# Attention's last frame: two steps without second scores moved to the third frame, side work spread over other steps

## The diff under test

The switch of the lag from six to eight steps now comes at step 38, so steps 38 and 39 (the third frame's sixth and seventh, counted from zero) have no second scores, and steps 48 and 49 have. In the last frame (`dd == DUOS`) the side pieces take other steps: statistics a step behind the add, `invert` and `spread` two steps later and the outputs one step later; of the last odd output two of four parts and a gate come in the drain's first step. Fillers are seven in that frame instead of six. The computation is the same.

```diff
--- before.py
+++ after.py
@@ -48,7 +48,7 @@
 MROW = 3 * HR
 LAG, LATE_LAG = 6, 8
 PAIRS = B * H // 2
-LIGHT = PAIRS - 16
+LIGHT = 38
 STEPS = PAIRS + LATE_LAG + 2
 ROW = D + 3
 RING = 4
@@ -706,10 +706,21 @@
                 elif r == 4 and odd > 0:
                     gate(odd)
                 if dd > DUOS:
-                    if r in (4, 5):
+                    if r == 0:
+                        gate(odd - 1)
+                        out_part(odd, 2)
+                        out_part(odd, 3)
+                    elif r in (4, 5):
                         out_part(even, 2 * r - 8)
                         out_part(even, 2 * r - 7)
                     elif r == 8:
+                        turn_rows(even)
+                elif dd == DUOS:
+                    if r in (6, 7, 8, 9):
+                        out_part(even, r - 6)
+                    elif r in (14, 15):
+                        out_part(after, r - 14)
+                    if r == 15:
                         turn_rows(even)
                 elif even >= 0:
                     if r in (5, 6, 7, 8):
@@ -727,7 +738,7 @@
                 if dd == 1 and r in (13, 15):
                     pe.wait_ge(v_ok, 3)
                     keep_busy(5)
-                elif dd == DUOS and r in (1, 2, 9, 10, 11, 12):
+                elif dd == DUOS and r in (1, 2, 5, 10, 11, 12, 13):
                     pe.wait_ge(h_ok, odd + 1)
                     keep_busy(5)
                 elif dd > DUOS and r in (1, 2, 6, 7, 9):
@@ -941,15 +952,15 @@
                         high_x(dd + 1, 1)
                 if r == 3 and dd >= 3:
                     copy_rows(2 * dd - 5)
-                elif r == 12 and 2 <= dd <= DUOS:
+                elif r == (12 if dd < DUOS else 15) and 2 <= dd <= DUOS:
                     copy_rows(2 * dd - 4)
 
             def later_pieces(dd, r):
-                if r == 1 and dd >= 3:
+                if r == (1 if dd < DUOS else 2) and dd >= 3:
                     centre(2 * dd - 5)
                 elif r == 7 and dd > DUOS:
                     centre(2 * dd - 4)
-                elif r == 11 and 2 <= dd <= DUOS:
+                elif r == (11 if dd < DUOS else 14) and 2 <= dd <= DUOS:
                     centre(2 * dd - 4)
                 if r in (12, 13) and dd + 1 < DUOS:
                     normed(2 * dd + r - 10)
@@ -1166,13 +1177,16 @@
                         low_x(dd + 1, 1)
                 if r == 4 and dd >= 3:
                     copy_gate(2 * dd - 5)
-                elif r == 13 and 2 <= dd <= DUOS:
+                elif r == 13 and 2 <= dd < DUOS:
                     copy_gate(2 * dd - 4)
+                elif r == 0 and dd > DUOS:
+                    copy_gate(2 * dd - 6)
 
             def later_pieces(dd, r):
                 odd, even, after = 2 * dd - 5, 2 * dd - 4, 2 * dd - 3
-                if odd > 0 and r == 0:
+                if odd > 0 and r == (0 if dd <= DUOS else 1):
                     add_out(odd)
+                if odd > 0 and r == (0 if dd < DUOS else 1):
                     row_stats(odd)
                 if dd > DUOS:
                     if r == 2:
@@ -1182,17 +1196,30 @@
                     elif r == 6:
                         add_out(even)
                         row_stats(even)
+                elif dd == DUOS:
+                    if r == 3:
+                        invert(even)
+                    elif r == 4:
+                        spread(even)
+                    elif r == 10:
+                        add_out(even)
+                    elif r == 11:
+                        invert(after)
+                    elif r == 12:
+                        spread(after)
+                    elif r == 13:
+                        row_stats(even)
                 elif even >= 0:
                     if r == 1:
                         invert(even)
                     elif r == 2:
                         spread(even)
+                    elif r == 8:
+                        invert(after)
                     elif r == 9:
                         add_out(even)
                     elif r == 10:
                         row_stats(even)
-                    if r == (8 if dd < DUOS else 10):
-                        invert(after)
                     elif r == 11:
                         spread(after)
 
@@ -1423,9 +1450,9 @@
                 if dd > DUOS:
                     if r == 3:
                         weigh_sums(2 * dd - 4)
-                elif dd >= 2 and r == 3:
+                elif dd >= 2 and r == (3 if dd < DUOS else 5):
                     weigh_sums(2 * dd - 4)
-                elif dd >= 2 and r == 12:
+                elif dd >= 2 and r == (12 if dd < DUOS else 13):
                     weigh_sums(2 * dd - 3)
                 if r == 13 and dd < DUOS:
                     add_out_bias(2 * dd)
```

## The program it belongs to

```python
h = concat([patches @ tok_W.T + b + pos, txt], axis=1)          # (8, 164, 256)
x = layernorm(h)
q, k, v = split heads of x @ Wq.T + bq, ...                     # 16 heads of 16
q_stp, k3, v3 = q @ Wqs.T + bqs, k @ Wks.T + bks, v @ Wvs.T + bvs
scores = (q @ k.T + q_stp @ cross(k3, v3).T) * temp
h = h + softmax(scores) @ v (heads joined) @ Wo.T + bo
x = layernorm(h)
e = argmax(softmax(x @ Wg + bg)); w = its probability
h = h + w * (silu(x @ W1[e] + b1[e]) @ W2[e] + b2[e])
```

## Where the time went without the edit

| | before |
|---|---|
| median of 3 runs | 429.35 us (429.2 to 432.0) |
| the profiled execution, its own time | 429.12 us |
| its span | 427.3 us |
| TensorE busy | 348.4 us (82%) |
| VectorE busy | 173.3 us (41%) |
| ScalarE busy | 153.5 us (36%) |
| GpSimd busy | 106.2 us (25%) |
| mean granted TensorE clock | 0.885 |

### Profiler output for the unedited kernel

One profiled execution on the slowest core, in us unless ns is written; L12 is line 12 of the kernel. 1 busy time (PEld: TensorE's weight loads), 2 busy tenths in 40 slices (PEclk: granted clock), 3 DMA queues, 4 the chain that ended last, 5 costly groups with the idle time before them and its releaser, 6 DMA issues.

```text
span 427.3 us, 7849 instructions
## 1 busy us (share of the span) xinstructions
PE 348.4 (82%) x2708; PEld 281.8 (66%) x2709; DVE 173.3 (41%) x442; ACT 153.5 (36%) x344; POOL 106.2 (25%) x135
## 2 busy tenths in 40 slices
PE   0956926899999999978989773359999999999990
PEld 0745815676776777645555452349999999999980
DVE  0343402755665766672445465512132313232210
ACT  1053431466537554532334124023333333333320
POOL 4030190124324332521222100121232222223110
PEclk9985975999999999985868695559999999999997
DMA  8920291153045126594324003294646364643000
GB/s 234 306 75 2 52 146 40 39 131 71 14 109 117 36 69 152 118 313 138 100 74 142 16 16 115 64 351 139 230 127 230 123 225 140 205 164 123 3 0 0
DMA packets 34505, 50.73 MB, mean 119 GB/s; under 512 B 6279, under 2 KB 28214, under 8 KB 34350
## 3 DMA queue, kind: packets, MB, share of 16 engines
q1 hardware_dynamic: 29820, 45.27, 36.3%
q0 software_dynamic: 3328, 5.09, 4.6%
q10 hardware_dynamic: 1330, 0.02, 0.1%
HBM read 37.15 MB, written 3.72 MB: 96 GB/s over the span
## 4 chain that ended last, share of the span: by engine, by line
PE 63%; DVE 13%; DMA 8%; SPq 6%; issue 3%; POOL 3%; ACT 2%; DVEq 0%; POOLq 0%
PE bank L798 16%; PE bank L808 15%; PE bank L512 9%; PE bank L599 8%; PE bank L685 4%; PE bank L641 3%; PE bank L666 3%; DMA Hs<-in_txt 3%; DMA kb<-kl 2%; SPq L380 2%; DVE mx L1115 2%; SPq L390 2%; POOL kb L1407 1%; DMA hrow<-rows_dram,ids 1%; PE bank L623 1%
## 5 line engine op out<-in xcount | busy, mean ns | idle before, releaser
L1115 DVE TENSOR_REDUCE mx<-bank 82x4 f32<-82x656 f32 x64 | 53.4, 835 | 68.7 <-PE bank L641 68.4
L1000 ACT ACTIVATE ht<-bank,b1c 128x128 f32<-128x128 f32 x144 | 45.0, 364 | 81.6 <-PE bank L798 81.6
L798 PEld LDWEIGHTS bank<-xt,W1r 128*128 128x128 f32 x576 | 72.1, 197 | 2.7 <-DVE xt L1299 0.9
L798 PE MATMUL bank<-xt,W1r 128*128 128x128 f32 x576 | 72.4, 281 | 0.5 <-DVE xt L1299 0.5
L808 PE MATMUL bank<-W2s,ht 128*128 x288 | 68.0, 379 | 0.0
L919 ACT ACTIVATE pt<-bank 82x656 f32<-82x656 f32 x64 | 45.5, 711 | 47.2 <-PE bank L666 47.1
L808 PEld LDWEIGHTS bank<-W2s,ht 128*128 128x128 f32 x288 | 52.0, 190 | 5.6
L1444 POOL DMA_INDIRECT out<-Y,ids x18 | 18.3, 1017 | 102.3 <-DVE Y L1321 102.3
L599 PE MATMUL bank<-wo_s,AO 128*82 128x256 f32 x112 | 35.3, 454 | 3.7 <-POOL AO L1400 2.4
L1383 POOL DMA_DIRECT2D qb<-nm x32 | 16.6, 522 | 82.1 <-DVE nm L1123 81.8
L1316 DVE TENSOR_TENSOR y<-bank,b_s 128x256 f32<-128x256 f32 x18 | 7.6, 425 | 70.7 <-PE bank L808 70.7
(11 more groups left out here) (175 smaller groups left out, 484.4 us busy)
## 6 DMA issues: line engine op xcount, KB each, us to landing
W1r<-in_w SPq DMA_DIRECT2D x36, 512.0 KB, 4.5
W2s<-in_w SPq DMA_DIRECT2D x32, 256.0 KB, 3.4
qb<-qh SPq DMA_DIRECT2D x32, 102.5 KB
kb<-kh SPq DMA_DIRECT2D x24, 102.5 KB
qb<-ql SPq DMA_DIRECT2D x16, 102.5 KB
rows_dram<-Hs SPq DMA_DIRECT2D x8, 160.0 KB
kb<-kl SPq DMA_DIRECT2D x12, 102.5 KB
b_s<-in_b SPq DMA_DIRECT2D x1, 1024.0 KB, 5.3
```

The costliest lines, as they stand in the source:

```text
L798: last = mm(bank[k // 2][:, P * (k % 2):P * (k % 2) + P], W1r[:, c % RING, d, P * k:P * k + P], xt[:, d, :], start=(d == 0), stop=(d == DC ...
L1000: fn(ht[:, k, :], bank[k // 2][:, P * (k % 2):P * (k % 2) + P], ACT.Silu, bias=b1c[:, k:k + 1]).then_inc(silu_ok, 1)
L1115: v.tensor_reduce(mx[:, m // 4 % 2, :, :, m % 4].rearrange("q c x -> q x c"), pair01[0:C, :, 0:T2].rearrange("p x (c t) -> p x c t", c=2), ...
```

## Measured

Faster: a run takes 2.6% less time than it did.

| | before | after |
|---|---|---|
| median, first chip | 429.33 us (4 runs, 429.2 to 432.0) | 423.12 us (4 runs: 419.19, 419.56, 426.68, 426.79) |
| ratio, its interval | | 0.974 (0.9693 to 0.9788) |
| the profiled execution, its own time | 429.12 us | 419.56 us |
| its span | 427.3 us | 417.8 us |
| TensorE busy | 348.4 us | 341.0 us |

The kernel got faster. By the medians the ratio is 0.986. The two upper times have a mean clock of 0.888, the two lower 0.907 and 0.910.

The account below looks back on a forecast made before the run. The last frame was taken as bound by VectorE at its start, then by TensorE at whichever clock is granted. Waits, moved work and filler summed to -4.1 us, clock -2 on average; forecast 423.0 us, range 417.5 to 428.5.

Parts of the forecast that it names:

- waits and moved work: Last frame and third frame: three shorter waits, second scores and a value product moved, and an added filler sum to -4.1 us.
- The one added filler: Last frame: one filler more than before costs perhaps 0.3 us.
- The three waits: Last frame: first scores of step 50, first output part, turning of maxima at step 60: -1.0, -1.1 and -1.3 us.
- The moved second scores: Two second scores and a value product leave full third-frame steps, -1.5 us, and return at steps 48 to 50, +0.5.
- The half output: 1.96 us leaves step 63 but returns at step 64 ahead of the last chain's value product: about zero.
- The clock: Last frame: one half-clock stretch may stay at full clock for some of its length, up to 5 us, on average -2.
- The way to 432: Clock falls later, covers ten more busy microseconds (+4 to 5 us), evened steps give half; no chance of its own given.

## Review

### Why the forecast held, and which of its steps did not

The forecast was 423.0 us, a gain of 6.3 us: 4.1 from waits and moved work, about 2 on average from TensorE's clock (these add to 6.1, not 6.3). The changed kernel took 423.12 us in the median on the first chip (before: 429.33) and 422.98 on another (before: 432.41), a gain of 6.2 and 9.4 us. Time and direction held, but the total came from a split that was partly wrong: 1.0 us of moved work did not show, and the clock gave 4 to 7 us where 2 were put on it. That the total came out so close on the first chip was in part luck.

**The main cause.** The order of the side work in attention's last frame made the gain: one VectorE lump a step, and nothing asked of TensorE before its bank is free. It acts in two ways. As waits and saved TensorE time it is worth about 3 us at equal clock, by a line through time against mean clock of 74 runs; and with shorter gaps and fillers together TensorE stays at 2.4 GHz for longer, which by the same line goes with another 4 to 7. Fillers by themselves are not the cause: four more of them in the old order's gaps gave 428.6 us, 2 us better than the kernel before on that chip. With all fillers of the last frame taken out of both kernels, the new order was still 6.3 us faster than the old one (8.3 and 2.0 us below the kernel before on their chips), 5.2 of it at equal clock. So without fillers the order shows itself as saved time; with them, which cost 3.8 us in the new order at equal clock, more of it shows as clock. The one added filler had been put at 0.3 us, and was not measured alone.

**The three waits held.** The forecast was that three waits of TensorE (1.06 us for a maximum behind an add and its statistics, 1.10 for a bank behind a copy of logits, 1.65 behind statistics and a reciprocal) would nearly go, -3.4 us together. All three are gone from the trace after, and TensorE's idle time in the whole frame fell from 5.3 to 2.2 us. The forecast's 4.1 us less the 1.0 that missed are 3.1, and 3.0, with a standard error of 0.6, is what was measured at equal clock. The step from the maximum of step 48 to that of step 49 fell from 2.68 to 1.36 us, with full clock in both; steps 59 and 60 together from 5.77 to 4.01 us, of which the end of step 60 ran at the lower clock before.

**The moved second scores missed.** They, and a value product, were to save 1.5 us of TensorE in the third frame and cost 0.5 in the last. With the lag switch alone put back to step 48, the kernel took 423.8 us against 423.0, and 0.1 us less at equal clock: nothing measurable. The traces show 0.58 us saved by step 47, 0.40 given back at step 48 and 0.25 at step 50. The saving was the mis-sized term. The two second scores brought 0.47 of their 0.76 us in steps 38 and 39, and the product 0.13 of its 0.77 in step 40: it had covered the round trip of turned and negated maxima, and TensorE now waits 0.50 us there. Busy time was taken for time on the path.

**The half output held.** It was put at zero, and with it back in step 63 the kernel took 422.9 us. From the maximum of step 63 to the output projection of sequence 6 it is 13.0 us either way, since the step's outputs run behind its maximum. That stretch was 11.7 us in the kernel before: an output part, transposed rows and gate logits moved into it from ahead of that maximum, a shift that the forecast did not name.

**The clock was mis-sized, and it is the larger part.** About 2 us were put on it, on the ground that one stretch might stay at full clock for some of its length. The mean clock rose by 0.013 on one chip and 0.022 on another, and over 74 runs of seven variants a hundredth of clock goes with 3.2 us: 4.2 and 7.0 us. The term was taken from the last frame's two stretches at 1.2 GHz (15.8 and 10.7 us in the profiled execution) as if only one were at stake. In fact the second, after step 60, went away in each of the four profiled executions with the new order and fillers. The first is still there: 6.7 us in the execution of 419.56 us, and 16.8 to 17.0 in the three others, as long as before (16.9 us, from 189.3 to 206.2). Ahead of the second, TensorE had been idle 1.65 us at step 60 in the kernel before, behind statistics and a reciprocal; without that wait, and with fillers, the clock stayed at full speed from step 55 to the frame's end in the execution of 419.56 us, and from step 56 in that of 424.76. Neither part did it alone in the one trace taken of each. In the old order with ten fillers the wait at step 60 was down to 0.80 us, and the clock was 0.50 again from 222 to 228 us. In the new order without fillers it was 0.52 from 211.2 to 218.2 us, and yet that kernel took 422.3 us, for it has no filler work to do.

**What half clock costs here.** With the time at half clock taken as 2 x (1 - mean clock) x time, the 30 runs of the kernel before rise by 0.38 us for each microsecond more at half clock, and the 10 runs after by 0.34. The page "TensorE: Matmul & The Clock Gate" of the Trainium skill, in its section "Terms", puts the penalty at half of the time spent at half clock. The measured price is lower than that; the reason is not shown. TensorE does wait for others in such a stretch: it was busy for 14.70 of 15.80 us in the first one before.

**The way to 432 did not come.** The forecast's strongest rival was a clock that falls later and covers ten busy microseconds more. The highest of ten times is 426.8 us.

**What stays open.** Why the clock fell at 188 us in one execution of the changed kernel and at 193 in another, with the same instructions ahead of it, no run shows. The same page of the Trainium skill says in its part on the clock gate that the window over which activity is judged runs freely and does not restart with a kernel, so that one kernel differs from run to run; the traces agree in that the place of the fall varies, and the window itself is not seen in them. Which of the moved lumps holds the second stretch at full clock was not tried one by one.

### What to carry to other kernels

Where small side jobs ride in the steps of a pipeline, give each step one job of the engine that the main engine waits for, and start a matmul only a step after its bank is read out; here that was worth 6 to 10 us of 431. Before reckoning work taken from a full step as a gain, look at what it had been covering. Where TensorE sits at its lower clock after a wait, price the whole stretch that follows the wait, not the wait alone, and take several runs: one program spread over 7 us by its clock.

### What the runs showed of the hardware

A clock of 1.2 GHz followed stretches in which no single gap of TensorE was long. Ahead of the first fall in the kernel before, TensorE was busy 2.09 of 4.3 us (185.0 to 189.3 us), its longest wait 1.06 us; ahead of the fall at 193.2 us in the changed kernel it was busy 6.77 of 8.30 us, its longest wait 0.79. The same program got mean clocks from 0.888 to 0.911 and times from 419.2 to 426.8 us, the higher the clock the shorter. Ten fillers where there had been six raised the mean clock by 0.009 and lowered the median by 2.0 us (ratio 0.9921, 0.9877 to 0.9964); none where there had been six left it the same within 0.7% (0.9972, 0.9934 to 1.0009).
